# First layer's cross attention: the masked rows' term on GpSimd, every second probability copy on ScalarE

## The chip, the cores and the metric

The kernel runs on one core of a Trainium2 chip. The time is the device time of one whole execution in microseconds. The core's compute engines are TensorE (PE in the profile, its weight loads PEld), VectorE (DVE), ScalarE (ACT) and GpSimd (POOL); each works through its own program in order and waits for the others by semaphores. TensorE's results land in PSUM banks, and VectorE and ScalarE carry them from there to SBUF; in this kernel GpSimd works on SBUF alone.

## What is computed

The program is a decoder of four layers, each with self attention, cross attention and a feed forward block, on an input of 32 batches x 128 rows x 128 features. The change touches the cross attention of the first layer, whose profile names begin with `L0x`:

```python
qh = (q @ w_q + b_q)...; kh = (k @ w_k + b_k)...; vh = (v @ w_v + b_v)...   # 16 heads of 8
scores = einsum('bhqd,bhkd->bhqk', qh, kh) * D_HEAD ** (-0.5)
scores = where(mask == 0, -10000.0, scores)
attn = softmax(scores, axis=-1)
out = einsum('bhqk,bhkd->bhqd', attn, vh)
return out @ w_o + b_o
```

The mask is one per query and key, and a masked score is -10000, not minus infinity. So a row whose live scores are all very low, or which has none, still gives weight to its masked keys. The kernel therefore adds the masked keys' part by itself: the sum of the masked keys' values (`masked_v`), times one number `e` per row and head, goes into the output, and `e` times the number of masked keys (`count`) goes into the row's sum.

## The kernel before

`attention16` builds all four attentions with 16 heads (`L0a`, `L0x`, `L2x`, `L3a`); only `L0x` is called with `where_mask`. The 32 batches go in 8 groups of 4. A group has 16 units, numbered `u` from 0 to 15: unit 4b+j is batch b of the group and heads 4j to 4j+3. Each engine has a function `units` with the order written out by hand:

- GpSimd makes `kmask` (L577), the keys of a batch spread over four heads, for each unit. It may be up to eight units ahead of TensorE (`s_psum`), and it starts on a group when VectorE has written that group's `kT` (`k_ready`), which happens during unit 12 of the group before. At unit 11 it turns the next group's masks into `score_bias` and `masked_k` (`masks`).
- TensorE, at unit u: `scores(u)` into one of four banks (a mask matmul L603, then L605), `transposes(u-3)` of the probabilities into one of two banks (L613), and at u = 3, 7, 11, 15 `values` of the batch whose last unit is u-4 (L625 for the masked rows' term, L630). After that come pieces of the next group's projections and of the last group's output: divisors at unit 3, outputs at 5, the transposes of xn at 7, q at 9, k at 11, v at 13 and the masked keys' values at 15.
- VectorE, at unit u: the row maximum of the scores (`row_max`: L773, then L775 which writes `nmax`), at u = 2, 6, 10, 14 `masked_terms` (L804 writes `masked_v_scaled`, L807 adds to `rsum`), then `copy_out(u-3)`, which carries the transposed probabilities to `probsT` (L788), then at the same four units `reciprocals`; and pieces for the groups before and after: the outputs' division at 4, xn at 5, `floors` (how many keys each row has masked, L813 first) at 9, qT at 10, kT (L825) at 12, the values `vpad` at 14.
- ScalarE, at unit u: four exponentials (L734) that also write the sums of the rows, at the last unit of a batch `e` (L739), and at units 3, 7 and 15 one copy of 128x512 from PSUM (rT, xnT, `masked_v`).

`values` of a batch waits until all four of its units are copied (`pt_ready`), and `transposes(u)` until the copy of unit u-2 has emptied its bank. `scores(u)` waits for the exponentials of unit u-4.

Of the kernel before, what the change touches and what calls it, by code (L numbers as in the profile page):

```python
# [22 lines left out]
G = 4  # L23
# [395 lines left out]
def attention16(p, name, w_q, w_k, w_v, w_o=None, cross=False, b_q=None, b_k=None, b_v=None, b_o=None,  # L419
# [15 lines left out]
    (xn_ready, xnT_psum, xnT_ready, q_psum, k_psum, v_psum, q_ready, k_ready, kmask_ready, v_ready, s_psum, max_ready,  # L435
     p_ready, t_psum, pt_ready, av_psum, r_ready, rT_psum, rT_ready, oT_ready, y_psum, x_done) = p.plan(
        xn_ready=G, xnT_psum=1, xnT_ready=1, q_psum=1, k_psum=1, v_psum=1, q_ready=1, k_ready=1, kmask_ready=U,
        v_ready=1, s_psum=U, max_ready=U, p_ready=U, t_psum=U, pt_ready=U, av_psum=G, r_ready=G,
        rT_psum=1, rT_ready=1, oT_ready=1, y_psum=1, x_done=1)
    ctx_in, mask_in, mask_ready, prep_ready = p.plan(ctx_in=16 * cross, mask_in=16 * (key_mask + 2 * where_mask),  # L440
                                                     mask_ready=(key_mask or 2 * where_mask), stage_prepared=0)
    raw_max, decayed, floor_steps, e_in, e_ready, z_psum, z_ready, ze_ready, sum_ready = p.plan(
        raw_max=U * where_mask, decayed=U * decay, floor_steps=4 * where_mask, masked_shift_ready=G * where_mask,
        masked_exp_ready=G * where_mask, masked_v_psum=where_mask, masked_v_ready=where_mask,
        masked_v_scaled=G * where_mask, masked_sum_steps=G * where_mask)
    r_steps, bias_added = p.plan(reciprocal_steps=G, bias_added=bool(b_o))
# [4 lines left out]
    with ExitStack() as ctx:  # L451
# [16 lines left out]
        if where_mask:  # L468
            mask_k, masked_k = t("mask_k", [128, G * S], I32), t("masked_k", [128, G * S])
            least, nfloor, count = (t(k, [128, 2, G]) for k in ("least", "nfloor", "count"))  # L470
            rowmax, eshift, e = (t(k, [128, G, H]) for k in ("rowmax", "eshift", "e"))
            z, ze = t("masked_v", [128, 2, GT]), t("masked_v_scaled", [128, G, D])
        if decay:
# [45 lines left out]
        with nc.Block(no_gpsimd_drain=True) as block:  # L519
# [24 lines left out]
            def _(pool):  # L544
                def masks(g, a):
# [7 lines left out]
                    if where_mask:  # L553
                        nc.gpsimd.tensor_scalar(masked_k[:], mask_k[:], 0.0, None, ALU.is_equal).then_inc(mask_ready.sem, 1)

                def negate(g, a, u):
                    heads = slice(4 * (u % 4), 4 * (u % 4) + 4)
                    pool.wait_ge(*decayed.at(g, u + 1))
                    nc.gpsimd.tensor_tensor(nmax[:, u // 4, heads], rowmax[:, u // 4, heads], minus[:], ALU.mult).then_inc(max_ready.sem, 1)  # L559

                def units(g, a, steps, first, last):
                    if first:
                        masks(g, a)
                    if decay and not steps:
                        for u in range(2):
                            negate(*before(g, a, u, 2))
                    for u in range(steps):
                        b, j = u // 4, u % 4
                        if u == 0:
                            pool.wait_ge(*k_ready.at(g, 1))  # L570
                        if not (first and u < 8):
                            pool.wait_ge(*s_psum.at(g, u - 7))
                        if u == 11 and not last:
                            masks(g + 1, 1 - a)
                        if decay and u >= 2 or decay and not first:
                            negate(*before(g, a, u, 2))
                        nc.gpsimd.tensor_tensor(kmask[:, b % 2, j].rearrange("p (c k) -> p c k", c=PER),  # L577
                                                kT[:, a, batch(b)].unsqueeze(1).to_broadcast([128, PER, S]),
                                                scaled_mask[:, PER * j:PER * j + PER].unsqueeze(2).to_broadcast([128, PER, S]),
                                                ALU.mult).then_inc(kmask_ready.sem, 1)  # L580
                prepare(pool)
                all_groups(pool, units)

            @block.tensor
            def _(pe):
# [22 lines left out]
                def transposes(g, a, u, first):  # L608
                    pe.wait_ge(*p_ready.at(g, u + 1))
                    if not (first and u < 2):  # L610
                        pe.wait_ge(*pt_ready.at(g, u - 1))
                    for c in range(PER):
                        last = nc.tensor.transpose(T_BANK[u % 2][:, batch(c)], probs[:, u % 4, batch(c)], p.ident[:])  # L613
                    last.then_inc(t_psum.sem, 1)

                def values(g, a, b, first):

                    pe.wait_ge(*pt_ready.at(g, 4 * b + 4))
                    if b == 0:
# [91 lines left out]
            def _(act):  # L711
                def units(g, a, steps, first, last):
                    def start(g, a):
                        act.wait_ge(*xnT_psum.at(g, 1))
                        nc.scalar.activation(xnT[:], M_BANK[:], ACT.Copy).then_inc(xnT_ready.sem, 1)

                    def masked_values(g, a):
                        act.wait_ge(*z_psum.at(g, 1))
# [6 lines left out]
                    for u in range(steps or AFTER):  # L725
                        if steps:
# [10 lines left out]
                            if where_mask and j == 3:  # L737
                                act.wait_ge(*e_in.at(g, b + 1))
                                nc.scalar.activation(e[:, b, :], eshift[:, b, :], ACT.Exp).then_inc(e_ready.sem, 1)  # L739
                        if u == LAG and not first:  # L740
                            act.wait_ge(*rT_psum.at(g - 1, 1))
# [11 lines left out]
            def _(dve):  # L753
# [29 lines left out]
                def copy_out(g, a, u, first):  # L783
                    b, j = u // 4, u % 4
                    dve.wait_ge(*t_psum.at(g, u + 1))
                    if j == 0 and not (first and b < 2):
                        dve.wait_ge(*av_psum.at(g, b - 1))
                    v.tensor_copy(probsT[:, b % 2, j, :], T_BANK[u % 2][:]).then_inc(pt_ready.sem, 1)  # L788

                def reciprocals(g, b):  # L790
                    dve.wait_ge(*p_ready.at(g, 4 * b + 4))
                    if where_mask:
# [4 lines left out]
                                  rrec[:, b, :].unsqueeze(2).to_broadcast([128, H, HD])).then_inc(r_ready.sem, 1)  # L797

                def masked_terms(g, a, b):

                    dve.wait_ge(*e_ready.at(g, b + 1))
                    if b == 0:
                        dve.wait_ge(*z_ready.at(g, 1))
                    v.tensor_tensor(ze[:, b, :].rearrange("p (h d) -> p h d", h=H),  # L804
                                    z[:, a, batch(b)].rearrange("p (h d) -> p h d", h=H),
                                    e[:, b, :].unsqueeze(2).to_broadcast([128, H, HD]), ALU.mult).then_inc(ze_ready.sem, 1)
                    v.scalar_tensor_tensor(rsum[:, b, :], e[:, b, :], count[:, a, b:b + 1], rsum[:, b, :],  # L807
                                           ALU.mult, ALU.add).then_inc(sum_ready.sem, 1)

# [55 lines left out]
                def units(g, a, steps, first, last):  # L865
# [1946 lines left out]
```

## Time and profile before

| what | value |
| --- | --- |
| median of 3 runs | 2936.29 us (2933.51 to 2936.5) |
| the profiled execution | 2948.26 us, its span 2946.4 us |
| busy in the span | PE 79%, PEld 52%, DVE 72%, ACT 52%, POOL 34% |
| mean granted TensorE clock | 0.904 of full speed |
| stretch of `L0x` in the span | about 319 to 660 us |

Busy time of TensorE is modelled from pipelined matmuls, so a busy TensorE need not be one at its peak. In a row of the timeline a matmul's end reaches into the start of the next one, so the work of TensorE is best read from start to start. Spans on GpSimd are rough.

### The profile page before, as it was taken

What the parts mean: (1) busy time and instruction counts of PE and PEld (TensorE: products, weight loads), DVE (VectorE), ACT (ScalarE), POOL (GpSimd) and SP (SyncE); (2) the same over time, 40 slices, a digit from 0 to 9 for tenths busy, and PEclk for the clock granted to TensorE, in tenths of its full rate; (3) what the DMA queues carried; (4) which work ended last, traced back from release to release, by engine and by line L of the source; (5) the groups of instructions that cost most, each with busy time, mean ns of one, the idle gap of its engine ahead of it and who ended that gap; (6) DMA issues with size and microseconds to landing.
All of it is one profiled execution on the core that took longest, in us unless ns stands there. A gap on an engine that the chain in (4) does not pass through costs nothing. (4 is left out here: it accounts for less than half of the span.)

```text
span 2946.4 us, 59576 instructions
## 1 busy us (share of the span) xinstructions
PE 2336.7 (79%) x16936; PEld 1538.5 (52%) x16940; DVE 2122.1 (72%) x6540; ACT 1543.9 (52%) x6573; POOL 990.2 (34%) x1122
## 2 busy tenths in 40 slices
PE   5999798989998974277608888999758888799845
PEld 3666455557775553276504445666325555466633
DVE  6787899978886767423436767887778888566688
ACT  4777566653333431033207896777007777565556
POOL 4444444520000002763576655553005555000000
PEclk9999999999998975599958999999779999899966
DMA  6300000000000010299810000000000000000000
GB/s 216 141 1 1 23 23 22 22 1 1 1 1 1 0 58 16 93 357 342 286 50 1 1 1 23 16 15 8 0 0 2 2 1 1 22 15 14 8 8 22
DMA packets 93061, 133.69 MB, mean 45 GB/s; under 512 B 15568, under 2 KB 51984, under 8 KB 92560
## 3 DMA queue, kind: packets, MB, share of 16 engines
q1 hardware_dynamic: 75408, 97.46, 9.9%
q0 software_dynamic: 8192, 16.79, 1.8%
q10 hardware_dynamic: 9216, 16.78, 1.5%
q8 instruction: 79, 1.29, 0.2%
q14 instruction: 166, 1.36, 0.1%
HBM read 86.94 MB, written 44.04 MB: 44 GB/s over the span
## 5 line engine op out<-in xcount | busy, mean ns | idle before, releaser
L734 ACT ACTIVATE L0x_probs<-bank,L0x_nmax 128x128 f32<-128x128 f32 x512 | 180.8, 368 | 115.5 <-DVE L0x_nmax L775 115.4
L734 ACT ACTIVATE L3a_probs<-L3a_scored,L3a_nmax 128x128 f32<-128x128 f32 x512 | 198.9, 390 | 77.6 <-POOL L3a_nmax L559 75.0
L734 ACT ACTIVATE L0a_probs<-bank,L0a_nmax 128x128 f32<-128x128 f32 x512 | 180.8, 371 | 77.2 <-DVE L0a_nmax L781 71.6
L734 ACT ACTIVATE L2x_probs<-bank,L2x_nmax 128x128 f32<-128x128 f32 x512 | 180.7, 370 | 73.8 <-DVE L2x_nmax L781 72.9
L2073 ACT ACTIVATE L2a_probs<-bank,L2a_nmax 128x128 f32<-128x128 f32 x512 | 179.7, 419 | 27.7 <-DVE L2a_nmax L2116 23.8
L577 POOL TENSOR_TENSOR L0x_kmask<-L0x_kT,L0x_scaled_mask 128x512 f32<-128x512 f32 x128 | 130.6, 1043 | 145.3 <-DVE L0x_kT L825 107.5
L577 POOL TENSOR_TENSOR L0a_kmask<-L0a_kT,L0a_scaled_mask 128x512 f32<-128x512 f32 x128 | 129.3, 1040 | 133.6 <-DVE L0a_kT L827 101.5
L577 POOL TENSOR_TENSOR L2x_kmask<-L2x_kT,L2x_scaled_mask 128x512 f32<-128x512 f32 x128 | 129.3, 1040 | 115.3 <-DVE L2x_kT L825 98.9
L1331 POOL DMA_INDIRECT L1f_got<-slot_y,L1f_rows x128 | 121.1, 946 | 103.4 <-DMA slot_y<-L1f_y 63.3
L1990 POOL TENSOR_TENSOR L2a_vmask<-L2a_v,L2a_temperature 128x512 f32<-128x512 f32 x128 | 130.9, 1044 | 74.4 <-PE bank L2007 67.5
L1535 DVE COPY L1f_y<-bank 128x512 f32<-128x512 f32 x64 | 43.8, 689 | 153.9 <-PE bank L1402 153.9
L605 PE MATMUL bank<-L3a_kmask,L3a_qT 128*128 128x512 f32 x256 | 137.9, 621 | 18.4 <-POOL L3a_kmask L577 17.9
L1321 POOL DMA_INDIRECT slot_x<-L1f_xn_all,L1f_rows x128 | 123.4, 964 | 78.3 <-DVE L1f_rows L1528 39.6
L2379 ACT ACTIVATE L3x_probs<-bank,L3x_nmax 128x128 f32<-128x128 f32 x256 | 91.2, 383 | 104.5 <-DVE L3x_nmax L2422 104.5
L1042 PEld LDWEIGHTS bank<-w_L_ffn_W,L0f_h 128*128 128x128 f32 x1024 | 124.1, 192 | 29.6 <-issue 29.6
L1079 ACT ACTIVATE L0f_relu<-bank 128x512 f32<-128x512 f32 x128 | 75.6, 597 | 120.3 <-PE bank L1033 119.3
L577 POOL TENSOR_TENSOR L3a_kmask<-L3a_kT,L3a_scaled_mask 128x512 f32<-128x512 f32 x128 | 133.0, 1040 | 8.6 <-DVE L3a_kT L827 8.5
L2073 ACT ACTIVATION_READ_ACCUMULATOR L2a_probs<-bank,L2a_nmax 128x1 f32 x512 | 131.9, 259 | 0.0
L605 PE MATMUL bank<-L0a_kmask,L0a_qT 128*128 128x512 f32 x256 | 131.6, 596 | 0.0
L605 PE MATMUL bank<-L0x_kmask,L0x_qT 128*128 128x512 f32 x256 | 131.6, 596 | 0.0
L605 PE MATMUL bank<-L2x_kmask,L2x_qT 128*128 128x512 f32 x256 | 130.7, 592 | 0.0
L781 DVE TENSOR_REDUCE L0a_nmax<-bank 128x4 f32<-128x512 f32 x128 | 87.9, 687 | 57.3 <-PE bank L605 56.7
(672 smaller groups left out, 6825.4 us busy)
## 6 DMA issues: line engine op xcount, KB each, us to landing
L1f_w_in<-L_ffn_kv SPq DMA_DIRECT2D x256, 128.0 KB
slot_x<-zeros SPq DMA_DIRECT2D x64, 256.0 KB, 3.4
L1f_x_in<-slot_x SPq DMA_DIRECT2D x64, 256.0 KB
slot_y<-L1f_y ACTq DMA_DIRECT2D x64, 256.0 KB, 4.4
x_res<-x SPq DMA_DIRECT2D x4, 512.0 KB, 5.6
w_L_ffn_W<-L_ffn_W SPq DMA_DIRECT2D x2, 1024.0 KB, 6.1
L0x_ctxT<-ctx_T SPq DMA_DIRECT2D x8, 256.0 KB, 3.0
L0x_mask_q<-mask_qk SPq DMA_DIRECT2D x8, 256.0 KB, 3.3
```

The costliest lines, as they stand in the source:

```text
L577: nc.gpsimd.tensor_tensor(kmask[:, b % 2, j].rearrange("p (c k) -> p c k", c=PER), kT[:, a, batch(b)].unsqueeze(1).to_broadcast([128, PER, ...
L605: mm(S_BANK[j][:], lhsT=qT[:, a, batch(b)], rhs=kmask[:, b % 2, j], start=not masked, stop=True).then_inc(s_psum.sem, 1)
L734: done = nc.scalar.activation(probs[:, u % 4, batch(c)], src[:, batch(c)], ACT.Exp, bias=nmax[:, b, h:h + 1], accum_out=rsum[:, b, h:h + 1])
L781: v.tensor_reduce(nmax[:, b, heads], src, axis=AX, op=ALU.max, negate=True).then_inc(max_ready.sem, 1)
L1042: last = mm(Y_BANK[e % 2][:, batch(b)], lhsT=h[:, (2 * e + half) % 8, batch(b)], rhs=w2[:, e, half, :], start=(half == 0), stop=(half == 1))
L1079: nc.scalar.activation(relu[:, n % 4, :], H_BANK[n % 4][:], ACT.Relu).then_inc(relu_ready.sem, 1)
L1321: nc.gpsimd.indirect_dma_start(xs[h][:, :], bass.IndirectOffsetOnAxis(ap=rows[:, b * K + i:b * K + i + 1].bitcast(U32), axis=0), xn[:, bat ...
L1331: nc.gpsimd.indirect_dma_start(got[:, b % G_RING, i, :], None, ys[h][:, :], bass.IndirectOffsetOnAxis(ap=rows[:, b * K + i:b * K + i + 1]. ...
L1535: v.tensor_copy(y[:, n % Y_RING, :], Y_BANK[n % 2][:]).then_inc(y_ready.sem, 1)
L1990: nc.gpsimd.tensor_tensor(vmask[:, b % 2, j].rearrange("p (c k) -> p c k", c=PER), vv[:, a, batch(b)].unsqueeze(1).to_broadcast([128, PER, ...
L2073: done = nc.scalar.activation(probs[:, b % 2, j, batch(c)], S_BANK[j][:, batch(c)], ACT.Exp, bias=nmax[:, b, h:h + 1], accum_out=rsum[:, b ...
L2379: done = nc.scalar.activation(probs[:, u % 4, batch(ch)], S_BANK[r][:, batch(ch)], ACT.Exp, bias=nmax[:, b, i:i + 1], accum_out=rsum[:, b, ...
```

## The change

GpSimd gets `masked_terms`, with a separate multiplication and addition in place of VectorE's one fused instruction; it runs after `kmask` of units 3, 7, 11 and 15, eleven units behind. GpSimd's `masks` moves from unit 11 to unit 13. ScalarE copies the odd units' transposed probabilities, VectorE the even ones, with a semaphore for each (`pt_even_ready`, `pt_odd_ready`). The split semaphores are in all four attentions, where VectorE still makes all the copies in the other three; `values` there waits for two semaphores in place of one.

```diff
@@ gpsimd
+                def masked_terms(g, a, b, first):
+
+                    if b == 0:
+                        pool.wait_ge(*z_ready.at(g, 1))
+                    if not (first and b == 0):
+                        pool.wait_ge(*av_psum.at(g, b))
+                    pool.wait_ge(*e_ready.at(g, b + 1))
+                    nc.gpsimd.tensor_tensor(ze[:, b, :].rearrange("p (h d) -> p h d", h=H),
+                                            z[:, a, batch(b)].rearrange("p (h d) -> p h d", h=H),
+                                            e[:, b, :].unsqueeze(2).to_broadcast([128, H, HD]), ALU.mult).then_inc(ze_ready.sem, 1)
+                    nc.gpsimd.tensor_tensor(extra[:], e[:, b, :], count[:, a, b:b + 1].to_broadcast([128, H]), ALU.mult)\
+                        .then_inc(extra_ready.sem, 1)
+                    pool.wait_ge(*extra_ready.at(g, b + 1))
+                    nc.gpsimd.tensor_tensor(rsum[:, b, :], rsum[:, b, :], extra[:], ALU.add).then_inc(sum_ready.sem, 1)
+
@@ gpsimd, units
-                        if u == 11 and not last:
+                        if u == (13 if where_mask else 11) and not last:
                             masks(g + 1, 1 - a)
...
+                        if where_mask and u % 4 == 3 and not (first and u < 11):
+                            h, ha, hu = before(g, a, u, 11)
+                            masked_terms(h, ha, hu // 4, first)
@@ tensor
-                        pe.wait_ge(*pt_ready.at(g, u - 1))
+                        pe.wait_ge(*(pt_odd_ready if u % 2 else pt_even_ready).at(g, u // 2))
...
-                    pe.wait_ge(*pt_ready.at(g, 4 * b + 4))
+                    pe.wait_ge(*pt_even_ready.at(g, 2 * b + 2))
+                    pe.wait_ge(*pt_odd_ready.at(g, 2 * b + 2))
@@ scalar
+                    def copy_odd(g, a, u, first):
+                        b, j = u // 4, u % 4
+                        act.wait_ge(*t_psum.at(g, u + 1))
+                        if j == 1 and not (first and b < 2):
+                            act.wait_ge(*av_psum.at(g, b - 1))
+                        nc.scalar.activation(probsT[:, b % 2, j, :], T_BANK[u % 2][:], ACT.Copy).then_inc(pt_odd_ready.sem, 1)
+
@@ scalar, units (after the four exponentials of unit u, and e)
+                        if where_mask and (u - LAG) % 2 and not (first and u < LAG) and (steps or u < LAG):
+                            copy_odd(*before(g, a, u, LAG), first)
@@ vector
-                def masked_terms(g, a, b):
...
@@ vector, units
-                            if where_mask:
-                                masked_terms(h, ha, hu // 4)
-                        if not (first and u < LAG) and (steps or u < LAG):
+                        if not (first and u < LAG) and (steps or u < LAG) and not (where_mask and (u - LAG) % 2):
                             copy_out(*before(g, a, u, LAG), first)
```

## Rows read from the trace of the kernel before

**Rows 1.** Windows, two groups: PE, PEld, DVE, ACT, POOL busy (instructions), clock, DMA, GB/s.

```profile
406.00:446.40 40.40, 36.73 (x287) 23.90 (x287) 36.79 (x94) 25.99 (x136) 20.19 (x19) 1.00 0.07 21
446.40:488.60 42.20, 38.17 (x287) 25.11 (x285) 38.05 (x93) 27.12 (x144) 19.89 (x19) 0.96 0.06 19
```

**Rows 2.** Waits, 360 to 640 us (seven groups): total, times, longest.

```profile
ACT L0x_probs L734 <- DVE L0x_nmax L775: 101.0, 88, 3.5
...
PE bank L625 <- DVE L0x_probsT L788: 20.9, 28, 1.8
```

**Rows 3.** TensorE's timeline, a group and a bit: start, length (us), line, operation.

```profile
434.43 0.38 PE L603 MATMUL bank<-L0x_score_bias,ident_bf 128*128 128x512 bf16 x1
...
435.94 0.38 PE L603 MATMUL bank<-L0x_score_bias,ident_bf 128*128 128x512 bf16 x1
...
437.96 1.16 PE L652 MATMUL bank<-w_L_xattn_w_v,L0x_ctxT 128*128 128x128 f32 x8 [0.35 <-DVE L0x_kT L825]
...
443.93 0.48 PE L625 MATMUL bank<-ident,L0x_masked_v_scaled 128*128 128x128 f32 x2 [1.79 <-DVE L0x_probsT L788]
...
446.35 0.38 PE L603 MATMUL bank<-L0x_score_bias,ident_bf 128*128 128x512 bf16 x1
...
452.83 0.48 PE L625 MATMUL bank<-ident,L0x_masked_v_scaled 128*128 128x128 f32 x2 [0.27 <-DVE L0x_probsT L788]
...
454.75 0.38 PE L603 MATMUL bank<-L0x_score_bias,ident_bf 128*128 128x512 bf16 x1
...
463.05 0.48 PE L625 MATMUL bank<-ident,L0x_masked_v_scaled 128*128 128x128 f32 x2 [0.27 <-DVE L0x_probsT L788]
...
464.96 0.38 PE L603 MATMUL bank<-L0x_score_bias,ident_bf 128*128 128x512 bf16 x1
...
472.73 0.48 PE L625 MATMUL bank<-ident,L0x_masked_v_scaled 128*128 128x128 f32 x2 [0.70 <-DVE L0x_probsT L788]
...
475.11 0.38 PE L603 MATMUL bank<-L0x_score_bias,ident_bf 128*128 128x512 bf16 x1
```

**Rows 4.** Timeline of all engines, unit 12: VectorE's and ScalarE's part.

```profile
435.70 0.69 DVE L773 TENSOR_REDUCE L0x_rowmax<-bank 128x4 f32<-128x512 f32 x1 [1.04 <-PE bank L605]
436.43 0.23 DVE L775 TENSOR_SCALAR L0x_nmax<-L0x_rowmax,L0x_nfloor 128x4 f32<-128x4 f32 x1
...
436.69 0.37 ACT L734 ACTIVATE L0x_probs<-bank,L0x_nmax 128x128 f32<-128x128 f32 x1 [1.19 <-DVE L0x_nmax L775]
...
437.74 0.37 ACT L734 ACTIVATE L0x_probs<-bank,L0x_nmax 128x128 f32<-128x128 f32 x1
```

**Rows 5.** Groups by line and shape, 360 to 640 us: count, busy us, mean ns, idle before.

```profile
L577 POOL TENSOR_TENSOR L0x_kmask<-L0x_kT,L0x_scaled_mask 128x512 f32<-128x512 f32 x110 | 112.4, 1043 | 129.5 <-DVE L0x_kT L825 91.8 <-PE bank L605 37.7
...
L788 DVE COPY L0x_probsT<-bank 128x512 f32<-128x512 f32 x111 | 75.7, 682 | 0.0
...
L775 DVE TENSOR_SCALAR L0x_nmax<-L0x_rowmax,L0x_nfloor 128x4 f32<-128x4 f32 x111 | 35.6, 321 | 3.9
...
L719 ACT ACTIVATE L0x_masked_v<-bank 128x512 f32<-128x512 f32 x7 | 4.2, 603 | 0.6 <-PE bank L660 0.6
L813 DVE TENSOR_REDUCE L0x_least<-L0x_score_bias 128x4 f32<-128x512 bf16 x6 | 4.1, 676 | 0.0
```

**Rows 6.** The tile masked_v_scaled: shortest, median, longest ns; first and last start.

```profile
L804 DVE TENSOR_TENSOR L0x_masked_v_scaled<-L0x_masked_v,L0x_e x32: 277/280/1171, 338.5 to 647.5; 128x128 f32<-128x128 f32 x32
```

**Rows 7.** ScalarE's timeline elsewhere: two copies of 128x512 back to back.

```profile
707.94 1.09 ACT L1079 ACTIVATE L0f_relu<-bank 128x512 f32<-128x512 f32 x2
```

**Rows 8.** GpSimd's timeline at unit 12: eight kmask in one row.

```profile
438.09 8.07 POOL L577 TENSOR_TENSOR L0x_kmask<-L0x_kT,L0x_scaled_mask 128x512 f32<-128x512 f32 x8 [15.32 <-DVE L0x_kT L825]
```

**Rows 9.** TensorE's timeline, last batch of the last group.

```profile
637.78 0.39 PE L603 MATMUL bank<-L0x_score_bias,ident_bf 128*128 128x512 bf16 x1
...
644.03 0.49 PE L625 MATMUL bank<-ident,L0x_masked_v_scaled 128*128 128x128 f32 x2
```

**Rows 10.** VectorE's timeline: kT at unit 12.

```profile
437.17 0.74 DVE L825 TENSOR_SCALAR L0x_kT<-bank,w_L_xattn_b_k 128x512 f32<-128x512 f32 x1
```

More of the change, by code:

```diff
@@ L435, in attention16 @@
     (xn_ready, xnT_psum, xnT_ready, q_psum, k_psum, v_psum, q_ready, k_ready, kmask_ready, v_ready, s_psum, max_ready,
-     p_ready, t_psum, pt_ready, av_psum, r_ready, rT_psum, rT_ready, oT_ready, y_psum, x_done) = p.plan(
+     p_ready, t_psum, pt_even_ready, pt_odd_ready, av_psum, r_ready, rT_psum, rT_ready, oT_ready, y_psum, x_done) = p.plan(
         xn_ready=G, xnT_psum=1, xnT_ready=1, q_psum=1, k_psum=1, v_psum=1, q_ready=1, k_ready=1, kmask_ready=U,
-        v_ready=1, s_psum=U, max_ready=U, p_ready=U, t_psum=U, pt_ready=U, av_psum=G, r_ready=G,
+        v_ready=1, s_psum=U, max_ready=U, p_ready=U, t_psum=U, pt_even_ready=U // 2, pt_odd_ready=U // 2, av_psum=G, r_ready=G,
         rT_psum=1, rT_ready=1, oT_ready=1, y_psum=1, x_done=1)
@@ L441, in attention16 @@
                                                      mask_ready=(key_mask or 2 * where_mask), stage_prepared=0)
-    raw_max, decayed, floor_steps, e_in, e_ready, z_psum, z_ready, ze_ready, sum_ready = p.plan(
+    raw_max, decayed, floor_steps, e_in, e_ready, z_psum, z_ready, ze_ready, extra_ready, sum_ready = p.plan(
         raw_max=U * where_mask, decayed=U * decay, floor_steps=4 * where_mask, masked_shift_ready=G * where_mask,
         masked_exp_ready=G * where_mask, masked_v_psum=where_mask, masked_v_ready=where_mask,
-        masked_v_scaled=G * where_mask, masked_sum_steps=G * where_mask)
+        masked_v_scaled=G * where_mask, masked_extra_ready=G * where_mask, masked_sum_steps=G * where_mask)
     r_steps, bias_added = p.plan(reciprocal_steps=G, bias_added=bool(b_o))
@@ L471, in attention16 @@
             rowmax, eshift, e = (t(k, [128, G, H]) for k in ("rowmax", "eshift", "e"))
+            extra = t("extra", [128, H])
             z, ze = t("masked_v", [128, 2, GT]), t("masked_v_scaled", [128, G, D])
@@ L566, in units @@
                             negate(*before(g, a, u, 2))
+                    if where_mask and not steps:
+                        for u in (3, 7):
+                            h, ha, hu = before(g, a, u, 11)
+                            masked_terms(h, ha, hu // 4, False)
                     for u in range(steps):
@@ L580, in units @@
                                                 ALU.mult).then_inc(kmask_ready.sem, 1)
+                        if where_mask and u % 4 == 3 and not (first and u < 11):
+                            h, ha, hu = before(g, a, u, 11)
+                            masked_terms(h, ha, hu // 4, first)
                 prepare(pool)
@@ L787, in copy_out @@
                         dve.wait_ge(*av_psum.at(g, b - 1))
-                    v.tensor_copy(probsT[:, b % 2, j, :], T_BANK[u % 2][:]).then_inc(pt_ready.sem, 1)
+                    v.tensor_copy(probsT[:, b % 2, j, :], T_BANK[u % 2][:]).then_inc((pt_odd_ready if u % 2 else pt_even_ready).sem, 1)
                 def reciprocals(g, b):
@@ L797, in reciprocals @@
                                   rrec[:, b, :].unsqueeze(2).to_broadcast([128, H, HD])).then_inc(r_ready.sem, 1)
-                def masked_terms(g, a, b):
[L801 to L808, printed above, removed]
                 def floors(g, a):
```

## The prediction, made before the changed kernel was run

> **What bounds the kernel now.** I read the windows of the first cross attention first, then its waits, then the timeline of one group engine by engine. In the windows a group takes 40.4 us, and two engines are close to full: TensorE 36.7 and VectorE 36.8, while ScalarE is busy for 26.0 and GpSimd for 20.2 [rows 1]. The waits show that the two hold each other up: TensorE waits for VectorE's copy of the transposed probabilities before every one of 28 `values`, 20.9 us in seven groups, 0.75 each; ScalarE waits 101 us for VectorE's `nmax` [rows 2]. So VectorE looks like the engine to relieve, and ScalarE like the one with room.
>
> The timeline of TensorE says how much relief is worth. Take a batch from the start of its first `scores` to the start of the `values` at the end of the same four units, and name the four batches of a group A (units 0 to 3), B, C, D. From row to row they take A 6.48, B 8.30, C 7.77, D 9.50, and from `values` to the next `scores` another 8.63 in all, a group of 40.68 [rows 3]. One unit of TensorE without a wait is 1.51 (434.43 to 435.94). A batch of four units is 6.04; B has the outputs and D the projection of v between its units, some 1.0 each (row of L652, whose 1.16 overlaps what follows), and C the projection of q, 0.87 as estimated from its 512 columns against L605's unit. That is 27.0 in a group without any wait, against 32.05 now: 5.0 us a group are lost, 40 us in eight groups. That is all there is to gain here.
>
> **What leaves VectorE.** Eight copies of 0.68 a group (some 0.6 from start to start, since the end of one overlaps the next) and four times the masked rows' term: 0.28 when alone, 1.17 at worst, and a second instruction of about its size [rows 5, 6]. That is some 8 of VectorE's 36.8 us. VectorE stops being full. This by itself sets no end any more, so I count it as nothing and ask what TensorE waits for next.
>
> **What ScalarE gets, and where.** Eight copies of 128x512 from PSUM. The same operation takes 0.60 (L719), and two in a row start 0.49 apart [rows 5, 7]. Throughput is no matter: 26 + 8 x 0.5 = 30 of 40. The place is. The copy of unit 4b+3, the last that `values` of a batch needs, stands on ScalarE behind the four exponentials of unit 4b+6. Those need `nmax` of 4b+6, which needs `scores(4b+6)`. From the start of `scores` to the start of its exponentials is 434.43 to 436.69, 2.26 us with nobody late; the fourth exponential starts 1.05 later, and what follows it 0.34 after that, so 1.39 for four [rows 3, 4]. Then the copy, 0.60, and 0.1 for the semaphore: `values` can begin 2.26 + 1.39 + 0.60 + 0.1 = 4.35 after the start of `scores(4b+6)`. TensorE itself is there after two units, 3.02. So each batch has a wait of 1.33 at least. VectorE's copy of the same unit stood behind the row maximum only, and batch A loses but 0.44 now.
>
> Batch by batch, from the start of the first `scores`, with exponentials of 1.39, a copy between two sets of them 0.49, and 0.70 for the last copy with its semaphore:
>
> - A: ScalarE starts at 2.26 and then never stops: exponentials, copy, exponentials, exponentials, copy. 2.26 + 1.39 + 0.49 + 1.39 + 1.39 + 0.70 = 7.62, against 6.48: +1.14.
> - B: the outputs put `scores(6)` at 4.02, its exponentials at 6.3; 6.3 + 1.39 + 0.70 = 8.39, against 8.30: +0.09.
> - C: `scores(10)` starts at 3.9, but VectorE is late: row maximum and `nmax` of unit 9 done at 3.75, a copy to 4.35, `floors` to about 5.6 (0.68 for L813, and three small ones that I put at 0.2 each from `nmax`), row maximum and `nmax` of unit 10 to 6.55 [rows 4, 5]. 6.55 + 2.09 = 8.64, against 7.77: +0.87.
> - D: VectorE's copy at unit 12 is gone, so kT is there before the projection of v, whose wait of 0.35 goes [rows 3, 10]; `scores(14)` at 4.02, exponentials at 6.3, `values` at 8.39, against 9.50: -1.11. This is the batch in which the masked rows' term on VectorE is slowest now.
>
> Sum: +1.0 us a group, 8 us in eight. In the last group there is no next group, and batch D takes only 6.25 now [rows 9]; by the sum of A it becomes 7.62, +1.4 in place of -1.1, so 2.5 more. Together **+10.5 us**.
>
> **What GpSimd gets.** Three instructions a batch, none of which the trace of before has on GpSimd. Bounds: above, each as long as `kmask`, 1.04; below, nothing [rows 5]. They have at most a quarter of kmask's columns (128 and twice 16 against 512), so I take 0.4, 0.25 and 0.25, 0.9 a batch. Three of the four batches have many units to spare. D has not: GpSimd comes to it after kT and four `kmask`. kT is done about 2.85 after the batch's start, `kmask` follow at 1.01 each (8.07 for eight), so the term begins at 7.05 and `masked_v_scaled` is there at 7.3 to 8.1, before 8.39 in either case [rows 8, 10]. VectorE's `reciprocals` at unit 14 wait for the sum, 7.95 by my value, and behind them are the values of the next group (about 1.4 with the reciprocals), done at 9.35; TensorE wants them when `values` are through, 1.42 after their start (452.83 to 454.75, less 0.5 for the divisors): at 9.81. So nothing. Cover: 0.45 us.
>
> **The rest.** `masks` two units later: GpSimd is up to eight units ahead and `floors` needs it at unit 9 of the next group's preparation, a batch and more later: nothing. The second wait before `values` in the other three attentions, 96 times: the trace shows no satisfied wait by itself; `nmax` ended at 436.66 and ScalarE began at 436.69, so 0 to 0.03 each, 0 to 3 us [rows 4]. TensorE's sequencer can take it while the transposes run; I take 0.
>
> The span was 2946.4 us and the execution 2948.26; it would become 2958.8. The profiled execution stood 12 us above the median of the runs, so I add the same 10.5 to the median: 2936.3 + 10.5 = **2946.8 us**, 0.36% slower. What a measurement of this kernel can tell from no change is 0.2%, 5.9 us.
>
> **Rivals.**
>
> 1. *Relief wins (faster).* If the odd copies landed as early as VectorE's do in A, each batch would lose 0.44, 1.76 a group in place of 5.0: -26 us, 2910. For it: VectorE is the fuller engine, and D improves in any case. Against it: 4.35 is a chain of durations of which none can shrink; this case needs the last copy done 3.46 after `scores(4b+6)`, that is, ahead of that unit's exponentials, and it stands behind them. Chance 0.10.
> 2. *The chain alone (no change).* No batch loses more than its 1.33, because A's exponentials of the batch before and C's late VectorE are absorbed: 4 x 1.33 = 5.3 against 5.0, +0.3 a group, 2.5 us; 2939. Chance 0.18.
> 3. *GpSimd late in D (slower still).* If its three instructions take as long as `kmask` each, the sum is there at 10.15, the next group's values at 11.5 in place of 9.81, and each group ends 1.7 later: +13 on top, 2960. It decides from 1.4 us for the three. A relative of it is the port: `masked_v_scaled` took 0.28 alone and 1.17 while GpSimd ran `kmask`, and `nmax` 0.32 in the mean against 0.23 in the quiet unit [rows 4, 5, 6]; if each of 32 last `nmax` were held up by GpSimd's 0.4, that too is 13 us, 2960. Chance of the two 0.08.
>    The Trainium skill says in "SBUF — State Buffer", section "Who interferes with whom", that VectorE and GpSimd share a port pair, taken by one of them for a whole instruction, when VectorE reads two inputs from SBUF or runs in a two-port mode; by that rule work moved from one to the other can come back as waiting. The trace agrees as far as the 0.28 and 1.17 go. By it the sum would be rival 3's; without it, mine.
> 4. *The clock.* One of the two groups shown ran with a mean granted clock of 0.96, part of it at the lower of the two levels, 1.2 instead of 2.4 GHz, and took 42.2 in place of 40.4 [rows 1]. If the longer waits before `values` brought that to every group, 8 x 1.8 = 14 more, 2961. But the wait that came before it in this kernel was D's, 1.8, and D's shrinks. Chance 0.04.
>
> **Chances and range.** My forecast has 0.60, with its own range 2941 to 2955: a copy's slot of 0.49 to 0.70, waits of 0 to 3 us, 0.5 us of lateness either way in two of four batches. Slower by over 0.2% are most of it and rivals 3 and 4: 0.72. Within 0.2%: rival 2 and the low end of the forecast, 0.18. Faster: 0.10. The range 2932 to 2962 leaves out rival 1 and little else.
>
> **What would show it.** In the changed profile TensorE should wait before L625 for ScalarE's copy, not VectorE's, 1.3 to 1.6 us in nearly every batch; VectorE's busy time in a group should fall from 36.8 to below 30 with waits for TensorE, ScalarE's rise to 30; A and C should be longer than now, D shorter; a group about 41.7. I would be wrong if TensorE found the copies done at `values`, if it waited there for GpSimd's `masked_v_scaled`, or if the exponentials of unit 4b+6 began well before 2.26 after their `scores`.

## The result and the profile after

The changed kernel takes 2968.52 us (median of 4 runs, 2962.86 to 2973.18), the kernel before 2934.9 beside it (2932.72 to 2936.5). The ratio is given as 1.0092, 95% interval 1.0070 to 1.0114. These two medians alone make it 1.0115, and why the given one is lower isn't known; beside the experiments below the kernel before took 2940.5 and 2940.3 us (17 and 18 runs), and 2968.52 / 2940.5 is 1.0095. It is slower, as forecast, but by 0.92% and not by 0.36%; on the median of before that is 27 us in place of 10.5, and 2968.52 lies above the range, which ended at 2962. The profiled execution took 2973.18 us with a span of 2971.5, 25.1 more than before. The stretch from the first `scores` of `L0x` to the last `values` within the units of its eighth group grew from 319.23 to 342.79 us: 23.6 of the 25.1 lie there.

Window of the changed kernel, one group, columns as in [rows 1]:

```profile
440.86:485.14 44.28, 36.47 (x286) 23.74 (x284) 32.28 (x76) 29.26 (x143) 22.90 (x31) 1.00 0.06 19
```

VectorE is relieved, 36.8 to 32.3 busy, though not to below 30 as the prediction had it: what stayed with it got longer, in the mean of seven groups `eshift` from 0.17 to 0.37, the copy to `rrep` from 0.33 to 0.48, a piece of the normalisation (L367) from 0.35 to 0.52 and `nmax` from 0.32 to 0.35, some 2.6 us a group together. ScalarE and GpSimd have taken the work, 26.0 to 29.3 and 20.2 to 22.9. No engine is near its limit, and yet a group takes 44.3 in place of 40.4. TensorE has the same 36.5 of work in it, so it waits. For what is in the waits, 360 to 660 us (total, times, longest):

```profile
DVE L0x_rowmax L806 <- PE bank L628: 62.7, 50, 3.2
...
PE bank L649 <- ACT L0x_probsT L746: 27.6, 19, 2.2
```

The wait before `values` (L625 before, now L649) was VectorE's [rows 2]; now it is for ScalarE's copy (L746), and twice as long on average (27.6 / 19 = 1.45 against 0.75). Nine more waits there, 14.2 us in all, are put down to `issue`: those of six batches B, 1.78 to 1.81 each, and three in the last group. They are the same wait, as far as the one at 472.07 shows: it ends 0.19 after ScalarE's copy (its rows are in the part on the chain). VectorE in turn stands waiting for TensorE's scores. TensorE's timeline, the group shown in [rows 3] and the next group's first batch (L626 is the mask matmul of `scores`, L649 the start of `values`):

```profile
440.86 0.38 PE L626 MATMUL bank<-L0x_score_bias,ident_bf 128*128 128x512 bf16 x1
...
449.29 0.48 PE L649 MATMUL bank<-ident,L0x_masked_v_scaled 128*128 128x128 f32 x2 [1.30 <-ACT L0x_probsT L746]
...
451.73 0.38 PE L626 MATMUL bank<-L0x_score_bias,ident_bf 128*128 128x512 bf16 x1
...
457.75 0.63 PE L636 MATMUL bank<-ident,L0x_probs 128*128 128x128 f32 x4 [1.76 <-ACT L0x_probsT L746]
...
461.16 0.48 PE L649 MATMUL bank<-ident,L0x_masked_v_scaled 128*128 128x128 f32 x2 [1.27 <-ACT L0x_probsT L746]
...
463.07 0.38 PE L626 MATMUL bank<-L0x_score_bias,ident_bf 128*128 128x512 bf16 x1
...
472.07 0.48 PE L649 MATMUL bank<-ident,L0x_masked_v_scaled 128*128 128x128 f32 x2 [1.78 <-issue]
...
473.99 0.38 PE L626 MATMUL bank<-L0x_score_bias,ident_bf 128*128 128x512 bf16 x1
...
482.75 0.48 PE L649 MATMUL bank<-ident,L0x_masked_v_scaled 128*128 128x128 f32 x2 [1.70 <-ACT L0x_probsT L746]
...
485.14 0.38 PE L626 MATMUL bank<-L0x_score_bias,ident_bf 128*128 128x512 bf16 x1
...
496.00 0.38 PE L626 MATMUL bank<-L0x_score_bias,ident_bf 128*128 128x512 bf16 x1
...
504.14 0.48 PE L649 MATMUL bank<-ident,L0x_masked_v_scaled 128*128 128x128 f32 x2 [1.22 <-ACT L0x_probsT L746]
```

Read as in the prediction, from the first L626 of a batch to its L649: D 8.43, A 9.43, B 9.00, C 8.76, and the next group's A (496.00 to 504.14) 8.14. The same reading over all groups, in us. "Usual" is the value that most groups have; the sums are over seven batches A, seven B, eight C and eight D:

| batch | usual before | forecast | usual after | sum before | sum after | difference | forecast difference |
| --- | --- | --- | --- | --- | --- | --- | --- |
| A | 6.47 | 7.62 | 8.15 (two of 9.4) | 45.31 | 59.65 | +14.3 | +8.0 |
| B | 8.07 | 8.39 | 9.00 | 56.71 | 62.55 | +5.8 | +0.6 |
| C | 7.77 | 8.64 | 8.76 (three of 9.7 to 10.0) | 62.12 | 72.33 | +10.2 | +7.0 |
| D | 9.49 | 8.39 | 8.42 | 72.65 | 67.33 | -5.3 | -6.4 |

The last D alone, in the last group, went from 6.25 to 7.64; the forecast was 7.62.

### The profile page after: what moved, and what is told of

Same layout as the page of the kernel before. It is cut to its first block and busy times, and to the rows that moved or that the text cites. A ratio compares the mean times of both kernels' runs of the same rounds, so it can differ in the third digit from the quotient of the medians.

```text
span 2971.5 us, 59780 instructions
## 1 busy us (share of the span) xinstructions
PE 2344.4 (79%) x16940; PEld 1546.3 (52%) x16940; DVE 2080.9 (70%) x6412; ACT 1571.6 (53%) x6637; POOL 1014.2 (34%) x1218
## 3 DMA queue, kind: packets, MB, share of 16 engines
q14 instruction: 136, 1.11, 0.1%
## 5 line engine op out<-in xcount | busy, mean ns | idle before, releaser
L597 POOL TENSOR_TENSOR L0a_kmask<-L0a_kT,L0a_scaled_mask 128x512 f32<-128x512 f32 x128 | 129.3, 1040 | 133.7 <-DVE L0a_kT L849 101.7
L597 POOL TENSOR_TENSOR L2x_kmask<-L2x_kT,L2x_scaled_mask 128x512 f32<-128x512 f32 x128 | 129.3, 1040 | 117.1 <-DVE L2x_kT L847 99.8
L597 POOL TENSOR_TENSOR L0x_kmask<-L0x_kT,L0x_scaled_mask 128x512 f32<-128x512 f32 x128 | 129.7, 1039 | 112.3 <-DVE L0x_kT L847 94.3
L806 DVE TENSOR_REDUCE L0x_rowmax<-bank 128x4 f32<-128x512 f32 x128 | 87.8, 686 | 74.6 <-PE bank L628 73.5
L597 POOL TENSOR_TENSOR L3a_kmask<-L3a_kT,L3a_scaled_mask 128x512 f32<-128x512 f32 x128 | 133.0, 1040 | 8.5 <-DVE L3a_kT L849 8.5
```

What stands on the lines that cost most here:

```text
L806: v.tensor_reduce(rowmax[:, b, heads], src, axis=AX, op=ALU.max, negate=True).then_inc(raw_max.sem, 1)
```

## The experiments

Theory 1, from the prediction and the trace after: the wait comes from the place of ScalarE's copy. It stands behind the four exponentials of unit 4b+6, which wait for that unit's scores, so a copy taken out of that place loses the wait, whichever engine makes it. Theory 2: GpSimd's part makes the time, by its terms coming late or by holding up VectorE. In the fences the line numbers differ a little from kernel to kernel.

**Each half alone.** The first kernel has ScalarE's copies alone: `masked_terms` is on VectorE as before, and `masks` at unit 11. The second has GpSimd's part alone: VectorE makes all the copies. Both edits are against the kernel after, and a `masked_terms` moved whole is left out.

```diff
-                        if u == (13 if where_mask else 11) and not last:
+                        if u == 11 and not last:
...
-                            masked_terms(h, ha, hu // 4, first)
...
+                            if where_mask:
+                                masked_terms(h, ha, hu // 4)
```

```diff
-                        if where_mask and (u - LAG) % 2 and not (first and u < LAG) and (steps or u < LAG):
-                            copy_odd(*before(g, a, u, LAG), first)
...
-                        if not (first and u < LAG) and (steps or u < LAG) and not (where_mask and (u - LAG) % 2):
+                        if not (first and u < LAG) and (steps or u < LAG):
```

> Only ScalarE's copies of the odd units; the masked rows' term stays on VectorE, masks at unit 11. Theory 1 (the last odd copy stands behind the exponentials of unit 4b+6, so every values waits for ScalarE): batches A 8.0, B 8.45, C 8.7, D 8.4 us from the first scores to values, slower than the kernel before by about 15 us, ratio 1.005, with TensorE waiting before L0x values for ScalarE's probsT. Theory 2 (the time is lost to GpSimd's new instructions: VectorE waiting for their sum and for the shared port): this kernel would be as fast as before or faster, ratio 0.99 to 1.00.

> Only the masked rows' term on GpSimd and masks at unit 13; VectorE makes all copies. Theory 1: batch A about 6.15, B 8.3, C 7.4 and D 8.2 with values waiting for GpSimd's masked_v_scaled, faster than before by about 13 us, ratio 0.9955. Theory 2: slower than before, ratio 1.003 to 1.01.

The copies alone: 2958.42 us, ratio 1.0062 (1.0045 to 1.0079), so some two thirds of the loss is there without GpSimd's part, though the two intervals just overlap. Its batches are A 8.00, B 8.74, C 8.74, D 8.42, and the wait is the one of the kernel after, in the waits of the same stretch:

```profile
PE bank L627 <- ACT L0x_probsT L724: 27.4, 19, 2.2
```

GpSimd's part alone: 2944.2 us, ratio 1.0023 (1.0004 to 1.0041). Theory 1 had expected a gain and missed; theory 2 had 1.003 to 1.01, so its sign is right, at the edge of what can be told from no change. C and D do gain (7.31 and 8.10), but A goes from 6.47 to 7.75, B from 8.07 to 8.52, and `values` to the next `scores` behind D from 2.42 to 3.36, for the next group's values stand behind the late sum on VectorE and the masked keys' values wait for them (L684, 0.89 below). Where A loses is in the timeline of all engines:

```profile
440.83 4.03 POOL L597 TENSOR_TENSOR L0x_kmask<-L0x_kT,L0x_scaled_mask 128x512 f32<-128x512 f32 x4
...
442.85 1.13 PE L684 MATMUL bank<-L0x_vpad,L0x_masked_k 128*128 128x128 f32 x8 [0.89 <-issue]
...
443.93 0.97 DVE L810 TENSOR_SCALAR L0x_eshift<-L0x_nmax 128x16 f32<-128x16 f32 x1
...
446.12 0.23 DVE L806 TENSOR_SCALAR L0x_nmax<-L0x_rowmax,L0x_nfloor 128x4 f32<-128x4 f32 x1
...
446.45 3.03 POOL L597 TENSOR_TENSOR L0x_kmask<-L0x_kT,L0x_scaled_mask 128x512 f32<-128x512 f32 x3
...
447.58 0.94 DVE L806 TENSOR_SCALAR L0x_nmax<-L0x_rowmax,L0x_nfloor 128x4 f32<-128x4 f32 x1
...
449.67 1.04 POOL L597 TENSOR_TENSOR L0x_kmask<-L0x_kT,L0x_scaled_mask 128x512 f32<-128x512 f32 x1 [0.18 <-PE bank L628]
...
449.74 0.99 DVE L806 TENSOR_SCALAR L0x_nmax<-L0x_rowmax,L0x_nfloor 128x4 f32<-128x4 f32 x1
...
451.56 0.48 PE L649 MATMUL bank<-ident,L0x_masked_v_scaled 128*128 128x128 f32 x2 [1.54 <-DVE L0x_probsT L819]
...
452.64 0.17 DVE L810 TENSOR_SCALAR L0x_eshift<-L0x_nmax 128x16 f32<-128x16 f32 x1
```

With the term between them, GpSimd comes later to its `kmask` (L597) and makes three without a stop and a fourth right behind them beside A's maxima. There two `nmax` take 0.94 and 0.99 in place of 0.23; `eshift`, beside the run before, takes 0.97 in place of 0.17. What counts is how much of a `kmask` is left when the short instruction starts, for the two end together: the last `nmax` at 450.73, its `kmask` at 450.71. That is so without exception: over the traces of all ten kernels here, 544 `nmax` and `eshift` of `L0x` began with more than 0.2 us of a `kmask` still to run, and each ended 0.02 to 0.03 after it; beside an idle GpSimd `nmax` took 0.23 and `eshift` 0.17 to 0.18 every time. With VectorE still making every copy, the 0.7 us that two `nmax` lose apiece end in TensorE's wait of 1.54. The Trainium skill, "SBUF — State Buffer", section "Who interferes with whom", says that VectorE and GpSimd share a pair of ports and that, where VectorE reads two inputs from SBUF or runs in a two-port mode, the one that has the pair holds it for its whole instruction while the other stands. The 544 agree with that; by which of the two conditions `nmax` and `eshift` come under it, no run here shows.

**The order on ScalarE.** The change as it is, but with the odd copy ahead of unit u's exponentials in place of behind them. This is the test of theory 1.

```diff
                     for u in range(steps or AFTER):
+                        if where_mask and (u - LAG) % 2 and not (first and u < LAG) and (steps or u < LAG):
+                            copy_odd(*before(g, a, u, LAG), first)
...
                                 nc.scalar.activation(e[:, b, :], eshift[:, b, :], ACT.Exp).then_inc(e_ready.sem, 1)
-                        if where_mask and (u - LAG) % 2 and not (first and u < LAG) and (steps or u < LAG):
-                            copy_odd(*before(g, a, u, LAG), first)
```

> The changed kernel with one thing moved: ScalarE copies unit u-3 ahead of the exponentials of unit u, not behind them. Theory 1: the wait before values goes (A about 6.2, B and C about 7.1); D is then held by GpSimd's term, which comes after kT and four kmask (values at 7.6), and VectorE's values of the next group at 9.9; about 25 us faster than before, ratio 0.9915. Theory 2: stays slower than before, ratio 1.005 to 1.01.

2919.32 us, ratio 0.9929 (0.9910 to 0.9948): as expected, and 1.6% under the kernel after, by where one instruction stands. B is 6.94 and C 6.90, with A 6.27, in most groups. In the timeline of a batch B (group 3, one of two in which it is 7.39):

```profile
451.52 0.38 PE L626 MATMUL bank<-L0x_score_bias,ident_bf 128*128 128x512 bf16 x1
...
451.72 0.60 ACT L746 ACTIVATE L0x_probsT<-bank 128x512 f32<-128x512 f32 x1 [0.36 <-PE bank L636]
...
453.03 0.39 PE L649 MATMUL bank<-ident,L0x_masked_v_scaled 128*128 128x128 f32 x2
...
453.38 0.37 ACT L767 ACTIVATE L0x_probs<-bank,L0x_nmax 128x128 f32<-128x128 f32 x1 [1.06 <-DVE L0x_nmax L808]
```

The copy (451.72) waits only for its transposes and runs in the time in which ScalarE would stand waiting for `nmax`; `values` starts 1.51 after unit 4b+6's `scores`, one unit of TensorE without a wait, and the exponentials come after it.

**Even units in place of odd.** ScalarE copies units 4b and 4b+2, still behind the exponentials, and VectorE the odd ones, so that unit 4b+3, the last one that `values` needs, is VectorE's again. The swap of the semaphores that goes with it is left out.

```diff
...
-                        if where_mask and (u - LAG) % 2 and not (first and u < LAG) and (steps or u < LAG):
+                        if where_mask and (u - LAG) % 2 == 0 and not (first and u < LAG) and (steps or u < LAG):
                             copy_odd(*before(g, a, u, LAG), first)
...
-                        if not (first and u < LAG) and (steps or u < LAG) and not (where_mask and (u - LAG) % 2):
+                        if not (first and u < LAG) and (steps or u < LAG) and not (where_mask and (u - LAG) % 2 == 0):
                             copy_out(*before(g, a, u, LAG), first)
```

> The changed kernel with the units swapped: ScalarE copies the even ones, still behind the exponentials, and VectorE the odd ones, among them the last of each batch. As many copies on ScalarE as in the changed kernel. Theory 1 (it is the place of the batch's last copy, behind the exponentials, that costs): no wait for ScalarE before values, A 6.2, B 7.6, C 7.3, D 7.6, ratio to before 0.996. Rival (ScalarE's load of exponentials and copies is too high, wherever they stand): as the changed kernel, 1.006 to 1.009.

2928.6 us, ratio 0.9955 (0.9938 to 0.9972), with A 6.53, C 6.94 and D 8.10; B, at 8.6, and D stayed longer than expected (7.6 each). ScalarE has as many copies as in the kernel after. Before `values` (L649) TensorE waits for them once, 0.8. What still waits for them is the transposes of two units on, a shorter wait (total, times, longest in the waits, 319 to 650 us):

```profile
PEld bank L636 <- ACT L0x_probsT L746: 17.6, 34, 2.7
...
PE bank L649 <- ACT L0x_probsT L746: 0.8, 1, 0.8
```

So it is not ScalarE's load that costs, but that the last copy of a batch stands behind a late set of exponentials.

**`masks` back at unit 11.** The prediction had costed their move at nothing. The kernel after, with that one line as before:

```diff
-                        if u == (13 if where_mask else 11) and not last:
+                        if u == 11 and not last:
```

> The changed kernel with GpSimd's masks back at unit 11. In the changed kernel's trace they run while VectorE normalises the next group's rows in batch B (1.57 us in place of 1.11). Theory 1 with this as a part of it: B falls from 9.0 to about 8.5, some 3 to 4 us less than the changed kernel, ratio to before 1.007 to 1.008. If the move costs nothing: as the changed kernel, 1.009, B 9.0.

2976.96 us, ratio 1.0139 (1.0118 to 1.0161): slower still, where a small gain was expected; the expectation had the wrong sign. B became 10.03. The timeline of all engines in it, from its first `scores` to its `values`:

```profile
466.85 0.38 PE L626 MATMUL bank<-L0x_score_bias,ident_bf 128*128 128x512 bf16 x1
...
468.26 0.40 POOL L564 TENSOR_TENSOR L0x_masked_v_scaled<-L0x_masked_v,L0x_e 128x128 f32<-128x128 f32 x1
...
469.12 2.03 POOL L597 TENSOR_TENSOR L0x_kmask<-L0x_kT,L0x_scaled_mask 128x512 f32<-128x512 f32 x2
...
470.36 0.82 DVE L808 TENSOR_SCALAR L0x_nmax<-L0x_rowmax,L0x_nfloor 128x4 f32<-128x4 f32 x1
...
471.69 1.82 DVE L367 TENSOR_SCALAR L0x_xn<-x_res,ln_scale,ln_shift 128x128 f32 x4
...
472.08 1.10 POOL L597 TENSOR_TENSOR L0x_kmask<-L0x_kT,L0x_scaled_mask 128x512 f32<-128x512 f32 x1 [0.93 <-PE bank L628]
...
474.15 0.50 DVE L808 TENSOR_SCALAR L0x_nmax<-L0x_rowmax,L0x_nfloor 128x4 f32<-128x4 f32 x1
...
474.69 0.37 ACT L765 ACTIVATE L0x_probs<-bank,L0x_nmax 128x128 f32<-128x128 f32 x1 [1.97 <-DVE L0x_nmax L808]
...
476.87 0.48 PE L649 MATMUL bank<-ident,L0x_masked_v_scaled 128*128 128x128 f32 x2 [2.92 <-issue]
```

The masks stand ahead of unit 11's `kmask` and of the term, and leave them for the time in which VectorE makes unit 5's `nmax`, the normalisation of the next x (L367) and unit 6's `nmax`. These take 0.82 + 1.82 + 0.50 = 3.14, in the kernel after 0.23 + 1.57 + 0.23 = 2.03; the difference of 1.11 is about that of the batch, 10.03 to 9.00. From the exponentials (474.69) to `values` it is 2.18, ScalarE's chain as ever. With the term on GpSimd, unit 13 is thus the cheaper of the two places. B is not all of the loss: the stretch of `L0x` is 359.45 for 342.79, of which seven batches B make 7 us, and the mean granted clock is 0.95 (360 to 680 us) for 0.98 (360 to 660), so part of it is the clock's.

**The split semaphores alone.** The kernel before with two semaphores in place of `pt_ready`, and VectorE making every copy. Shown is the wait before `values`; the wait of the transposes and the copies' signals follow it.

```diff
...
-                    pe.wait_ge(*pt_ready.at(g, 4 * b + 4))
+                    pe.wait_ge(*pt_even_ready.at(g, 2 * b + 2))
+                    pe.wait_ge(*pt_odd_ready.at(g, 2 * b + 2))
```

> The kernel before with the copies' semaphore split in two and nothing else: one more wait before each values in all four attentions. Expected: 1.000, at most 3 us more. If the extra wait were a part of the loss: 1.002 or more.

2942.43 us, ratio 1.0006 (0.9993 to 1.0019): no change. The 96 extra waits in the other attentions are free to within 0.2%. In `L0x` A took 6.58 for 6.47 and D 9.60 for 9.49, so a second wait may cost 0.1 there; the whole time doesn't show it.

**What GpSimd's part is worth once the order is right.** Copy first, but the masked rows' term on VectorE and `masks` at 11 (the edits of the first and the third kernel together); and copy first with GpSimd's term of a group's third batch moved ahead, to right behind the last `kmask` of its own group, so that it no longer stands behind four `kmask` of the next. The edit of the latter, against the kernel after and beside the copy's own move:

```diff
                     if where_mask and not steps:
-                        for u in (3, 7):
+                        for u in (7,):
...
-                        if where_mask and u % 4 == 3 and not (first and u < 11):
+                        if where_mask and u in (7, 11, 15) and not (first and u < 11):
                             h, ha, hu = before(g, a, u, 11)
                             masked_terms(h, ha, hu // 4, first)
+                        if where_mask and u == 15:
+                            masked_terms(g, a, 2, first)
```

> ScalarE's copies of the odd units ahead of the exponentials, the masked rows' term left on VectorE, masks at unit 11. If GpSimd's part is worth nothing by itself, as the run with only that part says: about as the run with the copies first, 0.992 to 0.995, with D at 7.5 to 7.6 and the masked keys' values waiting for VectorE. If it is worth what it takes off VectorE once the copies are right: 0.996 or more.

> Copies ahead of the exponentials as in the run before, and GpSimd computes the third batch's masked term after kmask of unit 15 of its own group, ahead of the next group's kT and kmask. In the run with the copies first, D still waits 0.4 for masked_v_scaled before values and 0.9 for VectorE, which waits for the sum, before the masked keys' values. Theory: both waits go, 1.3 a group, 9 us less than that run, ratio 0.990. If the shared port or VectorE's own load holds D: as that run, 0.993.

With the term on VectorE 2928.59 us, ratio 0.9955 (0.9937 to 0.9972), between what the two readings had said; on GpSimd, as in the change, 0.9929, and with the third term early 2907.58 us, ratio 0.9886 (0.9866 to 0.9905), the fastest kernel here. Its batches are A 6.10 (two of 7.7 and 8.0), B 7.40, C 6.90 and D 6.95, and the 3.36 behind D are back at 2.3. Its TensorE, at 37.6 of 40, is nearly full:

```profile
406.00:446.00 40.00, 37.58 (x298) 25.00 (x297) 34.50 (x80) 31.46 (x154) 24.44 (x33) 1.00 0.07 22
```

GpSimd's part is thus worth some 0.3% (0.9955 to 0.9929, with intervals that overlap) where the copies no longer wait, and another 0.4% with the third term early. With the order as in the change it is a loss of about as much (1.0062 to 1.0092, intervals that overlap, too). In the profiled executions part of that is the clock: over 360 to 660 us the mean granted clock is 1.00 with the copies alone and 0.98 in the kernel after. Whether GpSimd's part brings the clock down isn't shown.

## Why the prediction was right in sign and wrong in size

**The chain: right.** VectorE stopped being the limit and TensorE now waits for ScalarE's copy behind the exponentials of unit 4b+6, as written. Its pieces in a batch B of the kernel after (timeline of all engines):

```profile
466.25 1.97 POOL L551 TENSOR_SCALAR L0x_score_bias<-L0x_mask_q 128x512 bf16<-128x512 int32 x1
...
467.42 1.57 DVE L367 TENSOR_SCALAR L0x_xn<-x_res,ln_scale,ln_shift 128x128 f32 x4
...
468.30 1.49 POOL L555 TENSOR_SCALAR L0x_masked_k<-L0x_mask_k 128x512 f32<-128x512 int32 x1
...
469.89 0.37 ACT L765 ACTIVATE L0x_probs<-bank,L0x_nmax 128x128 f32<-128x128 f32 x1 [1.01 <-DVE L0x_nmax L808]
...
471.27 0.61 ACT L746 ACTIVATE L0x_probsT<-bank 128x512 f32<-128x512 f32 x1
```

From the first exponential to `values` (472.07) it is 2.18; the prediction had 1.39 + 0.60 + 0.1 = 2.09. The missing 0.09 is the semaphore, 0.19 from the copy's end (471.88). The order experiment and the one with the even units show the chain as the cause, not only as a fit.

**D: right.** 8.42 for 8.39, and 7.64 for 7.62 in the last group; only the seventh group's D took 9.28, with the copies alone too. GpSimd's three instructions took 0.41, 0.22 and 0.22, for 0.4, 0.25 and 0.25:

```profile
L564 POOL TENSOR_TENSOR L0x_masked_v_scaled<-L0x_masked_v,L0x_e 128x128 f32<-128x128 f32 x28 | 11.4, 406 | 33.4 <-PE bank L654 17.7 <-ACT L0x_e L770 15.8
L567 POOL TENSOR_TENSOR L0x_extra<-L0x_e,L0x_count 128x16 f32<-128x16 f32 x28 | 6.0, 216 | 0.0
L570 POOL TENSOR_TENSOR L0x_rsum<-L0x_rsum,L0x_extra 128x16 f32<-128x16 f32 x28 | 6.2, 220 | 2.2
```

The term in D began at 7.06 after the batch's start (447.92 - 440.86), for 7.05, and VectorE's reciprocals waited 1.87 for the sum, without holding TensorE up: behind D there were 2.44 us from `values` to `scores`, 2.42 before. So the cover named in the prediction held. In the kernel with the copy first D is 0.9 shorter, and the cover is gone: the gap of 3.36 is the same sum coming late for the next group's values.

**A: the term that failed most, +14.3 for +8.0.** The sum started ScalarE at 2.26 after the batch's first `scores`, a delay read in a quiet unit 12. Rows of VectorE, ScalarE and GpSimd at the start of A, in group 3 (first `scores` at 451.73) and group 4 (496.00), the groups counted from 0:

```profile
453.34 0.60 ACT L750 ACTIVATE L0x_masked_v<-bank 128x512 f32<-128x512 f32 x1
...
454.04 0.23 DVE L808 TENSOR_SCALAR L0x_nmax<-L0x_rowmax,L0x_nfloor 128x4 f32<-128x4 f32 x1
...
455.62 0.37 ACT L765 ACTIVATE L0x_probs<-bank,L0x_nmax 128x128 f32<-128x128 f32 x1 [1.67 <-DVE L0x_nmax L808]
...
493.01 4.03 POOL L597 TENSOR_TENSOR L0x_kmask<-L0x_kT,L0x_scaled_mask 128x512 f32<-128x512 f32 x4
...
496.11 0.97 DVE L812 TENSOR_SCALAR L0x_eshift<-L0x_nmax 128x16 f32<-128x16 f32 x1
...
497.60 0.61 ACT L750 ACTIVATE L0x_masked_v<-bank 128x512 f32<-128x512 f32 x1
...
498.30 0.23 DVE L808 TENSOR_SCALAR L0x_nmax<-L0x_rowmax,L0x_nfloor 128x4 f32<-128x4 f32 x1
...
498.64 0.37 ACT L765 ACTIVATE L0x_probs<-bank,L0x_nmax 128x128 f32<-128x128 f32 x1 [0.44 <-DVE L0x_nmax L808]
```

In group 4 `eshift` (496.11) starts in the last of four `kmask` (493.01) and ends with it, unit 0's maximum comes late behind it and a copy, 1.59 after `scores` for 1.27 in the quiet unit, and the exponentials start 2.64 after `scores` (498.64 - 496.00). From there ScalarE never stops, as forecast: 2.64 + 5.36 as in the sum + 0.09 for the semaphore = 8.09, against 8.14 measured. With the copies alone, where `eshift` is 0.17 and `nmax`, ending with a `kmask`, 0.39, they start at 2.50, and A is 8.00. In the kernel before it was 2.50 as well in groups 1 and 2, and 2.86 in the very group of [rows 3] (449.21 - 446.35); with the copies on VectorE, A was short all the same. So 0.24 of the 0.38 could have been read ahead of the change, in the unit where it counts, and 0.14 came with GpSimd's part. Both are short instructions of VectorE that end with a `kmask`: the relative of rival 3, in `eshift` besides the `nmax` that it named.

In group 3 `nmax` was there at 454.27 and ScalarE free at 453.94, yet it started at 455.62; A is 9.43. Group 5 is alike (9.38). These are the groups that begin the second and the third pass of the loop over groups, whose body holds two. Two such batches cost 2 x 1.25 = 2.5 us, and the late start with the semaphore's 0.09 and some rest 7 x 0.53 = 3.7: together 6.2 of the 6.3 that were missing.

**B: +5.8 for +0.6.** The sum put the exponentials of unit 6 at 6.3, 2.26 behind its `scores` with VectorE on time. But VectorE makes the normalisation of the next x (L367) in unit 5, ahead of unit 6's maximum, and the sum left it out. It takes 1.57 beside the masks (rows above), the maximum starts 1.81 after its `scores` (468.91 - 467.10) in place of 1.27, the exponentials came at 6.82 (469.89 - 463.07), and 6.82 + 2.18 = 9.00 is the batch. With the copies alone, and `masks` at 11, L367 takes 1.11 and the maximum starts 1.35 after its `scores`, which themselves came 0.09 later than in the sum; `nmax` is 0.32 for 0.23, the exponentials come at 6.53, and B is 8.74. So `masks` at unit 13, which the prediction put at nothing, cost B some 0.26 against that kernel, 1.8 us over seven batches; that they do it by L367 is argued from the overlap, for the two kernels differ in the masked rows' term as well. Part of the error is the reading too: the batch B in [rows 3] was 8.30, the usual one before is 8.07.

**C: +10.2 for +7.0.** The usual batch is 8.76, for 8.64: right. Three batches are 9.7 to 10.0. There the granted clock fell after a wait of 1.78 or 1.81 before `values` (0.57 over 516 to 520 and 605 to 609 us). In these windows, behind the first such wait (its `values` began at 426.14) and over the batch C of the next group, the clock is the third column from the end:

```profile
427.00:433.00 6.00, 6.00 (x43) 3.88 (x36) 2.89 (x9) 3.29 (x17) 0.80 (x3) 0.72 0.02 4
473.99:482.75 8.76, 7.07 (x32) 4.04 (x30) 6.94 (x21) 6.56 (x33) 0.80 (x3) 1.00 0.00 0
```

0.72 on average is a mix of the two levels, 1.2 and 2.4 GHz. The three cost 3 x 1.1 = 3.3 us, and 1.5 more in the time from B's `values` to C's `scores`; a fourth fall, in the seventh group behind D, cost 1.1. The kernel before had two such falls behind D, 3.96 and 4.02 for 2.42 from `values` to `scores`, 3.1 us that are in no batch of the table. So the clock's net price is some 3 us. The same wait of 1.78 at 472.07 was followed by a batch at 1.00, so the wait brings no fall each time, and the mean over `L0x` is 0.98 before and after: rival 4 is a small part, not the cause.

**The rivals.** Rival 1, that relief wins, fell: no batch but D got shorter. It is what happens when the order is right. Rival 2, that no batch loses more than 1.33, fell with 1.78 in B, 1.70 in C and two waits in A, of 1.76 and 1.27. Rival 3 was right in part: not by GpSimd being late, but by holding up VectorE's short instructions. The size was off by three terms: A's late start with its two odd groups (6.3), B (5.2), and C with the clock (3.2). With the 9.2 that the table's forecast adds up to, and 1.1 that D gained less, they make the 25.0 of its sums; the rest of the stretch gives 1.4 back. The step that failed is the 2.26 from `scores` to exponentials, the delay of a quiet unit, used for units in which VectorE is late. It was 2.64 in A, where `eshift` and `nmax` end with a `kmask`, 3.89 in the two groups at the loop's edge, and 2.79 in B (469.89 - 467.10), where the normalisation stands ahead. What holds ScalarE at the loop's edge, and when the clock falls, stays open.

## What to carry to other kernels

When work goes to an engine with room, ask where in its order it stands and what the instruction ahead of it waits for: ScalarE had 14 us of room in 40, and the copies, without GpSimd's part, cost 0.6% behind four exponentials and gained 0.45% ahead of them. Put work whose input is already there ahead of the instruction that will wait. And price a chain from the unit where it will run, with the neighbours' work of that moment in it, not from the quietest one.

## What was unexpected of the hardware

- Very short VectorE instructions lose most when GpSimd works on SBUF. An `nmax` of 128x4 or an `eshift` of 128x16 that starts beside a `kmask` of 1.04 ends 0.02 to 0.03 after it, so `nmax` took 0.23 to 1.09 and `eshift` 0.17 or 0.97, by how much of the `kmask` was left.
- Where the loop begins its second and third pass, ScalarE pauses. From the start of its copy of `masked_v` to its next instruction it is 2.28 in group 3 of the kernel after (453.34 to 455.62). In the fastest kernel here it is 2.26 and 2.54 there and 0.48 in the groups without an edge. Before the change it was 1.50 and 1.78, hidden in A (6.48 as elsewhere), and with the copies alone 1.47 and 1.53. What it is, and why it is longer with GpSimd's part, wasn't settled; in the fastest kernel it still costs 1.6 and 1.9 us (A 7.74 and 8.03 for 6.10).
- The same wait of 1.78 was followed by a fall of the granted clock, to 0.72 in the mean of 6 us, in one batch and by none in the next group's.
